# The order of one iteration in the software pipeline of a cosine attention stage: value projection, squares and the normalised output moved

**Profile.** One profiled execution on the slowest core, in us unless ns is written; L12 is line 12 of the kernel. 1 busy time (PEld: TensorE's weight loads), 2 busy tenths in 40 slices (PEclk: granted clock), 3 DMA queues, 4 the chain that ended last, 5 costly groups with the idle time before them and its releaser, 6 DMA issues. The chain is left out here.

```text
span 6902.3 us, 128995 instructions
## 1 busy us (share of the span) xinstructions
PE 6108.0 (88%) x50945; PEld 3483.3 (50%) x50945; DVE 4330.3 (63%) x7548; ACT 3522.1 (51%) x5768; POOL 2179.6 (32%) x1461
## 2 busy tenths in 40 slices
PE   7999987999766666999558999999999999999998
PEld 4666664444422222766434555555555555555554
DVE  3444443444258777332447888888787888888885
ACT  2434433666334443444434666666666666666664
POOL 0000000222123333000004555555555555555553
PEclk9999988999878888999768999999999999999998
DMA  1000000222200000000001111111111111111111
GB/s 52 1 1 1 1 1 16 52 53 50 53 5 0 0 0 0 1 0 0 0 22 30 34 38 44 32 40 43 32 37 44 34 34 47 34 34 46 37 40 26
DMA packets 183550, 174.87 MB, mean 25 GB/s; under 512 B 24021, under 2 KB 174070, under 8 KB 182774
## 3 DMA queue, kind: packets, MB, share of 16 engines
q1 hardware_dynamic: 182998, 167.18, 10.1%
HBM read 30.79 MB, written 2.10 MB: 5 GB/s over the span
## 5 line engine op out<-in xcount | busy, mean ns | idle before, releaser
L2279 POOL TENSOR_TENSOR local_ssum<-local_sq 128x512 f32<-128x512 f32 x384 | 697.6, 1817 | 2296.2 <-ACT local_sq L2067 2295.6
L2287 POOL TENSOR_TENSOR local_rot<-local_rot,local_inv_all 128x512 f32<-128x512 f32 x768 | 959.3, 1281 | 90.3 <-DMA local_inv_all<-local_inv 89.1
L1888 PE MATMUL banks<-local_y,local_Wqkv 128*128 128x512 f32 x1536 | 823.2, 618 | 63.9 <-ACT local_sq L2067 61.1
L860 POOL TENSOR_TENSOR cosine_summed<-cosine_probs 128x512 f32<-128x512 f32 x128 | 163.1, 1274 | 1653.9 <-ACT cosine_probs L750 1653.7
L2089 ACT ACTIVATE local_probs<-local_probs,local_npeak 128x1152 f32<-128x1152 f32 x384 | 482.8, 1257 | 355.8 <-DVE local_probs L2193 355.8
L2193 DVE TENSOR_TENSOR local_probs<-banks,band 128x576 f32<-128x576 f32 x768 | 546.2, 753 | 183.5 <-PE banks L1923 178.2
L2173 DVE TENSOR_TENSOR local_rot<-banks,local_rotary_scaled 128x512 f32<-128x512 f32 x768 | 525.8, 685 | 192.5 <-PE banks L1888 186.8
L2067 ACT ACTIVATE local_sq<-banks 128x512 f32<-128x512 f32 x768 | 459.5, 598 | 244.8 <-DVE local_sin L2174 238.1
L2180 DVE TENSOR_TENSOR local_rot<-local_rot,local_sin 128x1024 f32<-128x1024 f32 x384 | 505.4, 1316 | 41.1 <-DVE local_sin L2174 1.4
L1923 PEld LDWEIGHTS banks<-local_rot 32*128 32x128 f32 x12288 | 415.8, 185 | 224.8 <-issue 205.1
L2083 ACT COPY local_v<-banks 128x512 f32<-128x512 f32 x384 | 225.3, 587 | 595.6 <-PE banks L1901 595.1
(11 more groups left out here) (401 smaller groups left out, 11018.7 us busy)
## 6 DMA issues: line engine op xcount, KB each, us to landing
local_inv_all<-local_inv SPq DMA_DIRECT2D x768, 128.0 KB, 2.7
cosine_inv_all<-cosine_inv SPq DMA_DIRECT2D x256, 128.0 KB, 2.7
local_Wqkv<-in_L_ffn_Wqkv_quads SPq DMA_DIRECT2D x36, 256.0 KB, 2.9
local_Wo<-in_L_ffn_Wo_quads SPq DMA_DIRECT2D x6, 512.0 KB, 4.1
experts_w_W<-in_L_ffn_W SPq DMA_DIRECT2D x1, 2048.0 KB
out<-x SPq DMA_DIRECT2D x8, 256.0 KB, 2.3
local_W<-in_L_ffn_W SPq DMA_DIRECT2D x12, 170.5 KB, 2.4
cosine_w_Wqkv<-in_L_attn_w_kv SPq DMA_DIRECT2D x1, 1024.0 KB
```

The source lines that it names most:

```text
L1888: pe.matmul(seqs(banks[:, QK_BANK, :]), Wqkv[:, at:at + P], y_group(g), start=True, stop=True).then_inc(qk_projected, 1)
L2279: pool.tensor_tensor(ssum[:, n % 2, m, :], sq[:, 0, :], sq[:, 1, :], ALU.add).then_inc(square_summed, 1)
L2287: pool.tensor_tensor(a, a, twice(inv_all[:, n % 2, m, of_seq(s)]), ALU.mult).then_inc(united, 1)
```

**Starting point.**

| | value |
|---|---|
| time, median of 3 runs | 6904.16 us (6903.64 to 6904.45) |
| the profiled execution's own time | 6904.16 us |
| its span in the profile | 6902.3 us |
| granted TensorE clock, mean of the span | 0.934 |
| stage that the change touches | about 1145 to 1825 us of the span |
| busy in that stretch of 680 us | PE 633.96, DVE 269.70, ACT 420.37, POOL 163.13 us |
| granted TensorE clock in that stretch | 0.98 |

**Reference program.**

```python
xn = layernorm(x)
q, k, v = xn @ w_q, *split(xn @ w_kv)        # [rows, 16 heads, 64]
q, k = l2norm(q), l2norm(k)                  # per head and row
p = softmax(exp(scale) * (q @ k.T))          # over a sequence of 256
x = x + (p @ v) @ w_out + b_out
```

**Modification.** Nothing is added or removed; the same instructions with the same operands are issued in another order within an iteration, on three engines. TensorE issues the v projection ahead of the first half of the scores, and the k projection ahead of the second half. ScalarE squares q ahead of inverting the norms, copies v ahead of the first exponentials, and squares k between the two pairs of exponentials. VectorE normalises the output of pair i-4 ahead of taking q out of PSUM instead of after `clamp`.

```diff
--- before.py
+++ after.py
@@ -685,14 +685,14 @@
                         project(i, 0)
                     if (n := within(i - 1)) is not None:
                         norm(n)
+                    if within(i) is not None:
+                        project_v(i)
                     if (n := within(i - 2)) is not None:
                         score(n, 0)
                     if within(i) is not None:
-                        project_v(i)
+                        project(i, 1)
                     if (n := within(i - 2)) is not None:
                         score(n, 1)
-                    if within(i) is not None:
-                        project(i, 1)
                     if (n := within(i - 3)) is not None:
                         values(n, 0)
                         values(n, 1)
@@ -764,17 +764,18 @@
                 for i in range(FIRST, LAST + 1):
                     if (g := group_at(i, 1 - PAIRS)) is not None:
                         root(g)
+                    if within(i) is not None:
+                        square(i, 0)
                     if (n := within(i - 1)) is not None:
                         invert_norm(n)
+                    if within(i) is not None:
+                        copy_v(i)
                     if (n := within(i - 2)) is not None:
                         exp(n, 0)
                     if within(i) is not None:
-                        copy_v(i)
-                        square(i, 0)
+                        square(i, 1)
                     if (n := within(i - 2)) is not None:
                         exp(n, 1)
-                    if within(i) is not None:
-                        square(i, 1)
                     if (n := within(i - 3)) is not None:
                         invert_den(n)
                     if (g := group_at(i, 2 - PAIRS)) is not None:
@@ -838,12 +839,12 @@
                         measure(g)
                     if (g := group_at(i, 1 - PAIRS)) is not None:
                         normalize_x(g)
+                    if (n := within(i - 4)) is not None:
+                        normalize(n)
                     if within(i) is not None:
                         take(i, 0)
                     if (n := within(i - 1)) is not None:
                         clamp(n)
-                    if (n := within(i - 4)) is not None:
-                        normalize(n)
                     if within(i) is not None:
                         take(i, 1)
                     if (n := within(i - 1)) is not None:
```

**Outcome.** Change in run time: +0.53%.

The changed kernel took 6940.21 us (6939.4 to 6947.73, 5 runs) against 6904.45 us for the kernel before (median of 5 runs here): ratio 1.0053, 95% interval 1.0038 to 1.0067. It is slower. The profiled execution took 6945.1 us, its span is 6943.3 us.

A forecast was written before the change was run, and what follows sets the result against it. TensorE was taken to bound the stage. New waits of 7.9 us a group, 63 us over 8 groups, less 26 us saved, gave 37 us more: 6940 us, 0.5% slower, range 6920 to 6960.

The forecast's parts named there:

- TensorE bounds the stage: In the changed stage TensorE is busy for 634 of 680 us, so the change acts only through TensorE's waits.
- the 26 us of old waits: TensorE's k projection waiting 20.8 us for v's copy, v projection 5.0 us for q's copy; most should go.
- The new wait of the v projection: Ahead of TensorE's v projection, per group: 5 x 0.3 and 3 x 1.25 us, plus roughly 1.7 us for layer norm.
- A further 0.12 us an iteration: ScalarE's copy of v, now behind square and the norm's inverse: 8 x 0.12 us in each group.
- The sum: Over 8 groups, 63 us of added waits less 26 us saved: 37 us more.
- The way to the other side: Denominators ready when VectorE reaches normalize: only short waits left, about 6890 us; faster by over 0.2% had chance 0.06.

**Why the prediction was right, and which terms of it were off.**

The main cause: what VectorE does ahead of `take(i, 0)`, the copy of q out of PSUM for which TensorE's v projection waits, is no longer covered by work of TensorE. On VectorE, `normalize` of an older pair (its output times the inverse softmax denominators) now stands there too, behind `unite` (q and k of the pair before times their inverse norms) and, in two iterations of eight, behind the next group's layer norm, which both stood there already. TensorE has only the 0.64 us norm sums left to do ahead of the v projection. TensorE's wait there grew from 5.0 to 55.7 us in the 64 iterations of the stage. With `take(i, 0)` made VectorE's first work after `unite`, and TensorE's and ScalarE's new orders kept, that wait was 19.6 us and the kernel took 0.9993 of the time before (0.9984 to 1.0003), against 1.0053 (1.0038 to 1.0067) with the whole change.

1. TensorE bounds the stage, so only its waits count. Right: the stage grew by 42.0 us, of which 29.9 us are idle time of TensorE, and the parts ahead of it and behind it changed by only -3.4 and +2.4 us. A later transfer of the norms made VectorE wait longer too, and that counted only where it reached a wait of TensorE.

2. The moves should take away most of the 26 us of old waits. Right for 19.3 us of them: the k projection's wait for the copy of v fell from 20.8 to 1.5 us. The other 5.0 us were the v projection's own wait, which grew.

3. The new wait of the v projection was put at 0.3 us in five iterations of eight, 1.25 us in three, and 1.7 us a group for the layer norm, 55.6 us over 8 groups. Measured: 55.7 us. The parts are less exact than the sum: 0.21 us behind an output tile, 0 to 0.3 us behind the turning of x, mostly 1.06 us in an ordinary iteration, and 2.2 to 2.4 us in those with layer norm. The first iterations of the stage, with waits of 2.8 and 1.8 us and no output tiles yet to hide any, made up for the smaller waits. The prediction also had no `unite` in this chain, which waits for the transfer of the inverse norms. In two ordinary iterations it made the wait longer: in the one of 1.48 us `normalize` started at 1602.06 us, behind `unite`, while the inverse of the denominators had been ready since 1601.60. In one with layer norm the statistics could start only behind it, 1.48 us after the q projection.

4. A further 0.12 us an iteration, 7.7 us in all, was put down for the k projection waiting on a later copy of v. This term was too large: that wait was 1.5 us in the whole stage. In one iteration of the trace the copy of v ended at 1548.84 us, and the score block that TensorE runs meanwhile only at 1549.10.

5. A term is missing: the clock. Behind some of the long idle stretches TensorE ran at the lower of its two clock levels (0.50, 1.2 GHz), for 20.5 us in the steady part of the stage against none before (64 against 39 us with the stage's start and end), and was busy 12.1 us longer in all for the same instructions. With the layer norm moved behind `clamp`, which left `normalize` ahead of `take`, the longest waits and the stretches in the steady part went, and the kernel took 1.0018 (1.0009 to 1.0028) of the time before.

6. The sum: +37 us was forecast, +35.8 us measured by the medians and +41 us in the profiled execution. The forecast idle time (37 us) was 7 us too much, the forecast clock loss (nothing) 12 us too little, by the profiled execution. So the closeness of the total is partly two errors that offset each other.

7. The way to the other side, denominators ready when `normalize` is reached, did not happen where no output tile was in between. It did in four iterations of eight, where the wait was only 0.21 us, against 0.3 us forecast. With `normalize` put back alone the kernel still took 1.0015 (1.0006 to 1.0025) of the time before, as the layer norm and the late `unite` kept 38.3 us of waits alive. With `normalize` moved alone, under the old orders of TensorE and ScalarE, it took 1.0023 (1.0013 to 1.0032): the late `take` passes on to the copy of v, for which the k projection then waited 32.0 us instead of 20.8 us. Either half of the change costs something, so the loss is not `normalize` alone; it is all that stands ahead of `take`, against how much work TensorE has to cover it. With TensorE's order alone put back, the first score block covered most of the late `take` (12.0 us of waits), but the scores then waited 22.5 us for `unite` instead of 7.1 us, TensorE was busy 10.9 us longer than before, mostly by the lower clock, and the ratio was 1.0014 (1.0005 to 1.0024). ScalarE's new order is no part of the loss there: with that order of before put back as well the kernel took 6923.66 us instead of 6915.2 us.

**What to carry to other kernels.**

When engines run fixed programs, ask of a matmul that is moved earlier which copy it waits for, and what the copying engine does ahead of that copy. Here every operation ahead of that copy, even one of 0.7 us, and what that operation itself waited for, became idle time of the bounding engine once the matmuls that had covered it were gone. Count the cover (here 1.06 us of scores taken away) and the queue ahead of the copy separately for each kind of iteration, since those with rare extra work can weigh most: here the 12 steady iterations with layer norm hold 28 of the 55.7 us. Where TensorE gets new waits, look at the granted clock behind them before taking the sum as final.

**What the runs showed of the hardware that was not expected.**

The clock fell after some long waits and not after others: in the changed kernel after 2.39 us of idleness at 1578 us it was 0.50 within 2 us of the restart, after 2.41 us in the next iteration it stayed 1.00. Of the 12 waits of 2.2 to 2.4 us between 1182 and 1800 us, five were followed by such a stretch. They came again at the same places: in the profiled execution of its repeat, where the stage began 4 us later, they lay at 1231, 1333, 1422, 1586 and 1674 us instead of 1227, 1329, 1418, 1582 and 1670.

Between 1182 and 1800 us the kernel before, the one with `normalize` moved alone, the one with the layer norm behind `clamp` and the one with `take` first had no stretch at 0.50; their longest single waits there were 0.94, 1.35, 1.24 and 0.82 us. The kernel with VectorE's part undone had two, with waits up to 1.8 us. But the kernel with TensorE's part undone had three, though no wait there was above 1.35 us. In each of the three, two waits lay one score block apart, as 0.92 us ahead of 1404.45 and 1.09 us ahead of 1406.68; the same pair at 1488 and 1490 us was followed by no fall. So the traces do not give a length of wait that decides it. The Trainium skill, "TensorE: Matmul & The Clock Gate", section "What's actually happening", says that the clock gate sets one of two rates, 1.2 or 2.4 GHz, by how busy TensorE has been recently. The trace agrees: inside such stretches the granted clock was 0.50 in whole windows of 1 us and 1.00 between them, and in the steady part the lower level came only behind idle time.

VectorE and GpSimd slowed each other down. In the changed kernel the two multiplications of `unite` took 2.37 us, and GpSimd's sum that began 0.02 us after them 1.80 us; apart from each other, later on, the same took 1.29 us and 1.27 us:

```profile
1552.95 2.37 DVE L822 TENSOR_TENSOR cosine_qk<-cosine_qk,cosine_inv_all 128x512 f32<-128x512 f32 x2 [2.05 <-DMA cosine_inv_all<-cosine_inv]
1552.97 1.80 POOL L861 TENSOR_TENSOR cosine_summed<-cosine_probs 128x512 f32<-128x512 f32 x1 [1.02 <-ACT cosine_probs L750]
...
1575.55 1.27 POOL L861 TENSOR_TENSOR cosine_summed<-cosine_probs 128x512 f32<-128x512 f32 x1 [1.02 <-ACT cosine_probs L750]
...
1576.74 1.29 DVE L822 TENSOR_TENSOR cosine_qk<-cosine_qk,cosine_inv_all 128x512 f32<-128x512 f32 x2 [3.28 <-DMA cosine_inv_all<-cosine_inv]
```

Over the 64 pairs `unite` took 1.95 us on average instead of 1.49 us before, which makes up the 28.8 us that VectorE was busy longer (297.81 against 268.97 us). That alone cost little: with `take` first, VectorE was busy for 300.62 us and the kernel took 0.9993 of the time before. With TensorE's order put back it was part of the `unite` for which the scores waited: the one from 1402.43 us took 1.97 us beside a sum from 1401.98, and the scores behind it waited 0.92 us. The Trainium skill, "SBUF — State Buffer", section "Summary: rules for kernel authors", says that when VectorE has two operands in SBUF and GpSimd reads SBUF, the second to issue is blocked until the first has finished. The numbers agree with that: GpSimd's sum is longer by 0.53 us, somewhat less than one multiplication (half of 1.29 us), and the pair of multiplications by 1.08 us, somewhat less than the sum (1.27 us). They would fit if the sum ran between the two multiplications; the profile does not show the order.
